# Gate and base of a sparse feed-forward layer: 1,024 tokens per weight pass, and the place of the selection

### Which function is being tuned?

```python
xn = layernorm(x)                                  # x: 8192 tokens x 4096
s = silu(xn @ w_gate.T)                            # w_gate, w_up: 11008 x 4096
idx = top_k(-abs(s), 11008 // 2)                   # per token: the smaller half is set to 0
s[idx] = 0.0
attn = (s * (xn @ w_up.T)) @ w_down.T
base = xn @ W_base.T + b_base                      # 4096 x 4096
w = softmax(xn @ W_gate.T) - sigmoid(xn @ W_thr + b_thr) * 0.125    # 8 experts
w = where(w >= 0, w, 0);  w = w / sum(w)           # divisor 1 where the sum is 0
h = einsum('nd,erd->ner', xn, A_w)                 # 8 experts of rank 16
moe = einsum('ner,ne,eor->no', h, w, B_w) * 2
y = x + attn + base + moe
```

### Which lines change?

Gate and base run once, for all eight token tiles, with one bank of PSUM per tile: a weight piece is used by eight tiles, in pairs of pieces. The first two gate windows are mixed over the tiles in the order FIRST, with 19 weight buffers at the start. All counts move behind gate: beside base (ScalarE 36 of its 64) and beside the first 36 up blocks (28), which ScalarE writes to HBM unmasked. While the other 50 up blocks run, the 36 raw ones are loaded, masked and stored again, two transposed loads of masked s per block, and z, x and bias are added (two of 64 tiles per block: two loads, a store). Down loads the finished z into eight buffers. There is now one buffer for the value that is masked, and three for the counts.

```diff
-NSPILL = 36
-NRES = IT - NSPILL
-DORDER = list(range(NSPILL, IT)) + list(range(NSPILL))
+
+NRAW = 36
+NRES = IT - NRAW
+DORDER = list(range(NRAW, IT)) + list(range(NRAW))
 DSUBS = [(k, min(4, IT - k)) for k in range(0, IT, 4)]
+
+FIRST = [(0, 0), (1, 0), (2, 0), (3, 0), (0, 1), (1, 1), (2, 1), (3, 1),
+         (4, 0), (4, 1), (5, 0), (5, 1), (6, 0), (6, 1), (7, 0), (7, 1)]
+
+MSEQ = []
+for _i in range(IT - NRAW):
+    MSEQ.append((NRAW + _i, False))
+    if _i < NRAW:
+        MSEQ.append((_i, True))
...
-_g = [_flat("g", 4, WL[w] + (HEAD if w == NW - 1 else 0))
-      for w in range(NW) for _ in range(8)]
-_b = [[_flat("b", 4, 512) for _ in range(8)] for _ in range(NO)]
-ITEMS += _g + _g
-J_B = len(ITEMS)
-for _c in range(2):
-    for _o in range(NO):
-        ITEMS += _b[_o] + [("bw", _o, 1, 512)]
+ITEMS += [_flat("g", 4, WL[w] + (HEAD if w == NW - 1 else 0))
+          for w in range(NW) for _ in range(8)]
+for _o in range(NO):
+    ITEMS += [_flat("b", 4, 512) for _ in range(8)] + [("bw", _o, 1, 512)]
...
+NFIRST = 19
+J_N = J_U + 2 * NRAW
 SLOT, USE, PREV = [], [], []
 _cnt, _last = {}, {}
 for _j in range(NITEM):
-    if _j < 10:
+    if _j < NFIRST:
         _s = _j
-    elif _j < J_D:
-        _s = (_j - 10) % 6
+    elif _j < J_N:
+        _s = (_j - NFIRST) % 6
     else:
-        _s = (_j - J_D) % 4
+        _s = (SLOT[J_N - 1] + 1 + _j - J_N) % 4
...
+    sel = [at(f"sel{i}", S0 + 22016 * i, I, F16) for i in range(3)]
+    msk = at("msk", S0 + 66048, I, F16)
...
+            def zx_load(j):
+                hw, m = divmod(j, NM)
+                if j >= 2:
+                    sync.wait_ge(dZV[j % 2], 16 * (j // 2))
+                sync.dma_start(out=zu[j % 2][:, :], in_=z_h[m, hw, :, :]
+                               ).then_inc(dZU[j % 2], 16)
+                if j >= 2:
+                    sync.wait_ge(vZA, j - 1)
+                sync.dma_start(out=xu[j % 2][:, :],
+                               in_=x_h[m * 128:(m + 1) * 128, hw * 512:(hw + 1) * 512]
+                               ).then_inc(dXU[j % 2], 16)
+                if m == 0:
+                    if j > 0:
+                        sync.wait_ge(vZA, j)
+                    sync.dma_start(out=bu[:, :], in_=bb_h[:, hw * 512:(hw + 1) * 512]
+                                   ).then_inc(dBU, 16)
+
+            def raw_load(r):
+                if r >= 2:
+                    sync.wait_ge(dSP[r % 2], 16 * (r // 2))
+                sync.dma_start(out=rw[r % 2][:, :], in_=pt_h[r, :, :]
+                               ).then_inc(dRW[r % 2], 16)
+
+            for i in range(4):
+                sync.wait_ge(dRS[i], 16 * (NRAW // 4))
+            for n in range(4):
+                mst_load(n)
+            raw_load(0)
+            raw_load(1)
+            sync.wait_ge(pU, 2 * NRAW)
+            zx_load(0)
+            zx_load(1)
+            for n, (it, raw) in enumerate(MSEQ):
+                if raw:
+                    sync.wait_ge(vRM, it + 1)
+                else:
+                    sync.wait_ge(vU, 2 * (it - NRAW) + 2)
+                if n + 4 < len(MSEQ):
+                    mst_load(n + 4)
+                if raw and 1 <= it < NRAW - 1:
+                    raw_load(it + 1)
+                if not raw:
+                    for j in range(2 * (it - NRAW) + 2, 2 * (it - NRAW) + 4):
+                        if j < NO * NM:
+                            zx_load(j)
...
+                if j == 0:
+                    gpsimd.wait_ge(dX[0], 16)
+                if j == 8:
+                    gpsimd.wait_ge(dX[1], 16 * 2)
...
+            for e, (m, w) in enumerate(FIRST):
+                if w == 0:
+                    tensor.wait_ge(dXT[m % 2], 16 * (m // 2 + 1))
+                if e >= 8:
+                    tensor.wait_ge(aEV, e - 7)
                 for k in range(KT):
-                    if m == 0 and k % 4 == 0:
+                    if len(ws) <= 8 * w + k // 4:
                         ws.append(next_item())
-                    ins = mm(ps[m][:, :], xw(k, m),
-                             ws[k // 4][:, (k % 4) * 512:(k % 4 + 1) * 512],
+                    ins = mm(ps[e % 8][:, :], xw(k, m),
+                             ws[8 * w + k // 4][:, (k % 4) * 512:(k % 4 + 1) * 512],
...
+            for q in range(2, NW + NO):
+                gate = q < NW
+                n = WL[q] + (HEAD if q == NW - 1 else 0) if gate else 512
+                for s in range(4):
+                    wts = [next_item(), next_item()]
+                    if not gate and s == 3:
+                        wb = next_item()
+                        if q == NW:
+                            tensor.wait_ge(dHT, 16)
+                    for m in range(NM):
+                        if s == 0:
+                            tensor.wait_ge(aEV, 8 * (q - 1) + m + 1)
+                        for kk in range(8):
+                            k = 8 * s + kk
+                            ins = mm(ps[m][:, 0:n], xw(k, m),
+                                     wts[kk // 4][:, (kk % 4) * n:(kk % 4 + 1) * n],
+                                     k == 0, k == KT - 1 and gate)
...
+                        if k == 0:
+                            if it < 4:
+                                tensor.wait_ge(aEV, NEB - 8 + 2 * it + hf + 1)
+                            elif it - 4 < NRAW:
+                                tensor.wait_ge(aUR, 2 * (it - 4) + hf + 1)
+                            else:
+                                tensor.wait_ge(vU, 2 * (it - 4 - NRAW) + hf + 1)
...
+            for o in range(NO):
+                for _ in range(4):
+                    count(n)
+                    n += 1
+                base_out(o, 0)
+                if o % 2 == 0:
+                    count_half(n, 0)
+                base_out(o, 1)
+                if o % 2 == 0:
+                    count_half(n, 1)
+                    n += 1
+            for it in range(NRAW):
+                if n < 4 * ITERS:
+                    count(n)
+                    n += 1
+                if it < 4:
+                    scalar.wait_ge(dZS[it], 16 * 2 * NO)
+                else:
+                    scalar.wait_ge(dRS[it % 4], 16 * (it // 4))
+                for hf in range(2):
+                    scalar.wait_ge(pU, 2 * it + hf + 1)
+                    scalar.copy(out=rst[it % 4][:, hf * 512:(hf + 1) * 512],
+                                in_=ps[2 * (it % 4) + hf][:, :]).then_inc(aUR, 1)
+                scalar.wait_ge(aUR, 2 * it + 2)
+                scalar.dma_start(out=pt_h[it, :, :], in_=rst[it % 4][:, :]
+                                 ).then_inc(dRS[it % 4], 16)
...
+            def zu_store(j):
+                hw, m = divmod(j, NM)
+                scalar.wait_ge(vZA, j + 1)
+                scalar.dma_start(out=z_h[m, hw, :, :], in_=zu[j % 2][:, :]
+                                 ).then_inc(dZV[j % 2], 16)
+
+            for i in range(IT - NRAW):
+                for j in (2 * i, 2 * i + 1):
+                    if j < NO * NM:
+                        zu_store(j)
+                if i < NRAW:
+                    scalar.wait_ge(vRM, i + 1)
+                    scalar.dma_start(out=pt_h[i, :, :], in_=rw[i % 2][:, :]
+                                     ).then_inc(dSP[i % 2], 16)
...
+            def z_add(j):
+                hw, m = divmod(j, NM)
+                z = zu[j % 2]
+                vector.wait_ge(dZU[j % 2], 16 * (j // 2 + 1))
+                vector.wait_ge(dXU[j % 2], 16 * (j // 2 + 1))
+                if m == 0:
+                    vector.wait_ge(dBU, 16 * (hw + 1))
+                di(vector.tensor_tensor(out=z[:, :], in0=z[:, :], in1=xu[j % 2][:, :],
+                                        op=OP.add))
+                dw()
+                vector.tensor_tensor(out=z[:, :], in0=z[:, :], in1=bu[:, :], op=OP.add
+                                     ).then_inc(vZA, 1)
+
+            for n, (it, raw) in enumerate(MSEQ):
+                vector.wait_ge(dMST[n % 4], 16 * (n // 4 + 1))
+                if raw:
+                    vector.wait_ge(dRW[it % 2], 16 * (it // 2 + 1))
+                    vector.tensor_tensor(out=rw[it % 2][:, :], in0=rw[it % 2][:, :],
+                                         in1=mst[n % 4][:, :], op=OP.mult
+                                         ).then_inc(vRM, 1)
+                    continue
+                i = it - NRAW
                 for hf in range(2):
                     vector.wait_ge(pU, 2 * it + hf + 1)
-                    if it % 2 == 0 and hf == 0:
-                        vector.wait_ge(dMST[g % 3], 16 * (g // 3 + 1))
-                    if it < NSPILL:
-                        if it >= 2 and hf == 0:
-                            vector.wait_ge(dSP[it % 2], 16 * (it // 2))
-                        out = spst[it % 2][:, hf * 512:(hf + 1) * 512]
-                    else:
-                        o = (it - NSPILL) * TOK + hf * 512
-                        out = pT[:, o:o + 512]
```

(119 more changed lines are left out.)

443 lines of the change are left out of this document (172 added, 271 removed).

### What did one profiled run look like?

The page is one execution under the profiler, slowest core; times in us unless marked ns, Lnnn a source line. Parts: engine busy times, 40 slices in busy tenths (PEclk is TensorE's granted clock), DMA queues, the critical chain, the costliest instruction groups (busy, mean ns, idle before and its releaser), DMA issues.

```text
span 4583.6 us, 45004 instructions; the slowest of 8 cores (4527.1 to 4583.6 us)
## 1 busy us (share of the span) xinstructions
PE 4142.9 (90%) x18752; PEld 1846.5 (40%) x18752; DVE 980.5 (21%) x943; ACT 816.7 (18%) x657; POOL 481.7 (11%) x849
## 2 busy tenths in 40 slices
PE   4967998987999787989898999999999989889888
PEld 1423444433444333434344444444444434334334
DVE  3110002937500945900000000010000110110011
ACT  0000000965820764850000000000000000000000
POOL 0111111111111111110000000000000000000000
PEclk9988999998999998999999999999999999999999
DMA  8999999999999999999999555555654554554554
GB/s 186 192 187 135 168 173 207 180 192 216 181 182 187 207 197 221 185 196 118 112 94 116 108 93 100 95 94 96 152 105 107 127 115 82 125 120 78 124 124 95
DMA packets 323160, 661.36 MB, mean 144 GB/s; under 512 B 145296, under 2 KB 169872, under 8 KB 318864
## 3 DMA queue, kind: packets, MB, share of 16 engines
q0 software_dynamic: 121568, 432.22, 58.9%
q1 hardware_dynamic: 147248, 151.27, 16.6%
q10 hardware_dynamic: 54144, 75.00, 5.6%
HBM read 971.28 MB, written 88.08 MB: 231 GB/s over the span
## 4 chain that ended last, share of the span: by engine, by line
PE 71%; DMA 22%; SPq 4%; DVE 1%; issue 1%; ACTq 0%; another core or an unknown queue 0%; POOL 0%; DVEq 0%; ACT 0%; POOLq 0%
PE q L369 71%; DMA wst<-wbF 7%; DMA wst<-wgF 6%; SPq L237 3%; DMA wst<-wuF 3%; DMA xr<-x 2%; DMA y<-zb 2%; DMA wst<-wdF 1%; DMA xb<-x 1%; DVE zb L827 0%; DMA zb<-z_scr 0%; DVE lns L622 0%; PE q L423 0%; DVE zb L815 0%
## 5 line engine op out<-in xcount | busy, mean ns | idle before, releaser
L369 PE MATMUL q<-wst,xT 128*128 128x512 f16 (+1 forms) x7616 | 1702.7, 386 | 305.7 <-DMA wst<-wgF 118.9
L369 PEld LDWEIGHTS q<-wst,xT 128*128 128x128 f16 x7616 | 752.6, 100 | 1254.5 <-issue 424.8
L369 PE MATMUL q<-xT,wst 128*128 128x512 f16 x5504 | 1196.3, 381 | 36.0 <-DMA wst<-wuF 34.7
L369 PEld LDWEIGHTS q<-xT,wst 128*128 128x128 f16 x5504 | 540.0, 98 | 692.1 <-issue 48.3
L369 PE MATMUL q<-wst,pT 128*128 128x512 f16 x3200 | 728.7, 388 | 84.1 <-DVE zb L827 76.4
L541 ACT ACTIVATE junkA<-selA,midA 128x5504 int8<-128x5504 f16 x128 | 624.9, 4882 | 224.2 <-DVEq L723 184.4
L369 PEld LDWEIGHTS q<-wst,pT 128*128 128x128 f16 x3200 | 315.9, 99 | 487.6 <-issue 131.4
L369 PE MATMUL q<-wst,pTx 128*128 128x512 f16 x2048 | 461.6, 379 | 0.0
L730 DVE SCALAR_TENSOR_TENSOR junkD<-selD,midD,junkD 128x5504 f16<-128x5504 f16 x64 | 380.9, 5952 | 6.7
L355 POOL DMA_DIRECT2D wst<-wgF x348 | 199.4, 574 | 1241.6 <-PE q L369 1205.2
L369 PEld LDWEIGHTS q<-wst,pTx 128*128 128x128 f16 x2048 | 200.4, 98 | 241.6
(11 more groups left out here) (76 smaller groups left out, 532.7 us busy)
## 6 DMA issues: line engine op xcount, KB each, us to landing
wst<-wgF POOLq DMA_DIRECT2D x332, 512.0 KB, 14.9
wst<-wuF POOLq DMA_DIRECT2D x172, 512.0 KB, 6.8
wst<-wdF POOLq DMA_DIRECT2D x168, 512.0 KB, 6.9
wst<-wbF POOLq DMA_DIRECT2D x128, 512.0 KB, 14.8
msk<-s_scr SPq DMA_DIRECT2D x8, 2752.0 KB, 40.7
ms_scr<-msk SPq DMA_DIRECT2D x8, 2752.0 KB, 18.5
s_scr<-stg ACTq DMA_DIRECT2D x168, 128.0 KB, 12.5
xb<-x SPq DMA_DIRECT2D x8, 2048.0 KB, 12.9
```

What stands on the lines that cost most here:

```text
L369: ins = tensor.matmul(out, lhsT, rhs, start=start, stop=stop)
```

### How fast was the old version?

| what | value |
|---|---|
| time, median of 2 runs | 4793.56 us (4572.19 and 5014.94) |
| the profiled execution's own time | 4585.12 us |
| its span (slowest core; all: 4527.1 to 4583.6) | 4583.6 us |
| TensorE matmul busy, matmuls | 4142.9 us (90%), 18752 |
| VectorE busy | 980.5 us (21%) |
| ScalarE busy | 816.7 us (18%) |
| one ScalarE count over half of the values (128x5504), mean | 4.882 us |
| one ScalarE eviction of a gate bank, mean | 0.595 us |
| bytes moved by DMA on the core | 661.36 MB |
| mean granted TensorE clock, that core | 0.963 |

### Did it help?

The edit saved 3.6% of the run time.

The changed kernel takes 0.9643 of the time of the kernel before, 95% interval 0.9599 to 0.9686; the median of all 11 runs is 4424.73 us, the profiled execution took 4411.43 us with a span of 4,409.9 us. In some executions the cores of one die run at a lower clock and take longer, in either kernel; the ratio leaves them out, and the median of two runs that the table of before gives (4793.56 us) holds one such run.

What follows compares the result with a forecast made beforehand. TensorE was taken to bound the kernel, waiting for data where not busy. From 4,584 us: 341 us less (waits, clock and gaps, down's additions), 40 us more at the start, 85 us more in masked up; 4,370 us, range 4,250 to 4,520 us.

Steps and rivals of the forecast that it cites:

- the price of the masked part of up: Masked blocks of up: 59 us lost by the old stretch with spills, taken as 85 us for the heavier traffic.
- the point from which the sum started: Whole kernel: the sum started from the span of 4,584 us before the change.
- 205 us of waits: Gate and base: 32 matmuls per weight piece remove TensorE's waits for weights, 118.9 us in gate and 86.5 us in base.
- 60 us of clock and gaps: Gate and base: part of the time at lower clock (0.94 mid-gate) and small gaps go too, say 60 us.
- the start gives 40 us back: Start: turning all eight token tiles while weights load, together with two gate windows, costs about 40 us.
- ScalarE's counts cost nothing: Raw up blocks: two counts of 4.9 us and two evictions of 0.6 us just fit a 13.8 us block.
- the additions leave down for a gain of 76 us: Down: TensorE's 76.4 us wait for the eviction standing in line behind DMA-fed additions goes.
- The rival, a chain of one store and one load per block: Masked up: 38 instead of 13.8 us per block over 32 blocks, 770 us more, about 5,050 us; slower by over 2% 0.06.

### Why the time fell by less than forecast

The time fell by 3.6%. Two things are to be explained: what the change gained, and what it gave back in up, which is the main reason why it gained less than forecast.

The main cause of the gain is that the selection left gate. Before the change gate read a 1 MB weight piece for 16 matmuls and the DMA engines were full (share 1.03). While that stream ran beside gate's own stores alone, from 460 to 680 us, matmuls were busy for 220 of 220 us. When the selection's loads and stores of 2,752 KB ran beside it, TensorE waited 84.3 us for gate weights, and the granted clock was 0.94. When the gate pieces of the changed kernel were fetched twice, with no selection beside them, gate kept its length and the ratio was 0.9593, against 0.9643. So in gate the halved weight stream won nothing and the place of the selection did. In base the halving counts: when the base pieces were fetched twice in the changed kernel, beside the whole selection, base took 718 instead of 545 us and the ratio was 0.9996. That it came out at the time of before is chance, as that base was also about 140 us longer than the one before the change (577 us); the run shows that the selection of all eight tiles can stand beside base only with half the weights, and doesn't price the 32 us that base gained. That it was the selection's transfers in gate, and not its counts, is argued from the waits, which were for weights; no run separates the two.

What was given back: while the last 50 blocks of up ran, TensorE waited 136.3 us for the masked product. With the loads, additions and stores of z taken out of this part the wait was 1.3 us and the kernel took 4266.41 us; with plain loads in place of the transposed ones the wait was 31.3 us and the kernel took 4311.19 us. The changed kernel took 4424.73 us. So it is the z work and the transposed loads together. Whether they meet in the DMA engines (share 1.09) or in the issuing queue of SyncE, which waited or issued for 480 of 500 us, is open.

The prediction was 4,370 us, from a span of 4,584 us: gate and base with the start 225 us less, down 76 us less, the masked part 85 us more. Measured were 187 us less, 116 us less and 130 us more, so 174 us in place of 214 us; the median of 4424.73 us lies in the range of 4,250 to 4,520 us. The step that failed is the price of the masked part of up: the prediction put 85 us on it, and it measured 130 us, or 174 us against a masked part without z work. Misses of 38 us in gate and base and of 40 us in down went opposite ways and cancelled, by luck. A second step failed beside it, the point from which the sum started: 4793.56 us, the median of two runs, was the time at hand, and set against it 4,370 us promised 8.8%; the sum started from the span of 4,584 us, 210 us below, and the text did not say so. Point by point:

- That one weight piece per 16 matmuls makes TensorE wait, and that halving the stream wins 205 us of waits and 60 us of clock and gaps: neither mechanism nor size was right. Without the start, which was a term of its own, 265 us were forecast for gate and base, and they gained about 142 us (187 us less the 45 us that were won by 460 us); the sum with the start, 225 us against 187 us, looks near because the start was wrong the other way. After the start, the waits for gate weights came only where the selection ran beside the stream. The stretch from 460 to 680 us of the kernel before already showed this, and the prediction did not use it.
- That the start gives 40 us back, since all eight tiles are turned early: wrong in direction. The wait for turned tiles did grow from 62.2 to 93.1 us, but the old start also waited 34.6 us for weights and 36.6 us for an eviction by 458 us. At 460 us the changed kernel has 1,660 matmuls behind it (639 + 1,021), the kernel before had 1,449 (747 + 702): 211 more, worth 45 us at 0.2155 us.
- That ScalarE's counts cost nothing: right beside the raw blocks of up, where 2,339 matmuls filled 504.5 of 504.5 us. Beside base the prediction gave them no price, and there TensorE waited 46.5 us for evictions, the largest wait in base. Some 27.5 us of it are counts: ScalarE counts 42 us at a stretch before it looks at a bank, began with a wait of 36.2 us for VectorE, and took the first z bank of base only at 1,389.1 us, while TensorE had ended its first window by 1,373.8 us and stood still for 16.1 us. The other 19.0 us are z stores that had not landed: eight banks are now evicted in a group through four z buffers, so the second four wait for the stores of the first. The kernel before, with four banks in a group, waited 1.3 us for evictions of base.
- That the additions leave down for a gain of 76 us: low. Down got 116 us shorter, with the clock at 1.00 instead of 0.97.
- That the masked part of up costs 85 us: this is the term that decided. It was scaled by guess from the old stretch with spills; the wait came to 136.3 us at 19.4 us per block. The scaling has a slip too: the 26 us lost in 220 us stand against 194 us of matmuls, so that 497 us of matmuls lose 66 us and not 59 us. Up grew by 130 us and not by 174 us because it no longer loses the 44 us that it lost before the change (1,233.6 against 1,189.5 us). Without the z work the pace was 13.6 us per block, with plain instead of transposed loads 15.2 us.
- The rival, a chain of one store and one load per block, was named for this place with a period of 38 us. The period was 19.4 us, as the landings were 5.9 to 7.5 us and not 18.2 us. The chain was there, SyncE waited 200.7 of 500 us for z stores, but it was not what had to be removed: with the loads freed from the stores the pace was 20.1 us, the landings were 11.0 us for z and 13.3 us for x, and SyncE spent 461.0 of 500 us issuing.

So of the 304 us that the change saves, gate and base and the start bring 187 us and down 116 us, and up takes 130 us back. With the additions left in down the rest of the change has a ratio of 0.958 (0.9491 to 0.9668): trading down's waits for up's brought nothing that the runs show.

### What carries over to other kernels?

Ask of a full DMA queue what it carries beside the stream that TensorE waits for: a share of 1.03 with weights alone had no gaps, and the same share with the selection beside it had 84.3 us of waits for gate weights. Look for a stretch of the profile with the suspect alone before giving it the blame. Work that is moved from a stage with 76 us of waits into another must be priced there by everything that stage already moves, transposed loads first. When a chain of waits is freed and nothing gets faster, look at what the freed engine does with its time: here SyncE's 200.7 us of waits for stores turned into longer issuing (279.5 to 461.0 of 500 us). And when a run with one part made worse comes out at the old time, compare it stage by stage before saying that it undid the gain: here base was 140 us longer than it was in the kernel before.

### What was not expected of the hardware?

- A cast weight stream at 302 GB/s read per core (190 pieces of 1.049 MB in 660 us) filled the DMA engines on all eight cores (share 1.02 to 1.04) and left no gap in the matmuls.
- Two transposed loads per masked block, beside stores and loads, cost 4.2 us per block against plain loads of the same bytes on the slowest cores (19.4 against 15.2 us) and 2.7 us by the medians of the cores; with the plain ones the DMA engines moved 234 instead of 191 GB/s. Beside weights alone they are cheap: from 3,080 to 3,213 us of the changed kernel the share is 0.58 and TensorE is busy for 132.93 of 133 us.
- A transposed load of 256 KB held the issuing queue of SyncE for 1.1 us at the least; from 2,400 to 2,900 us the mean was 2.9 us in the kernel without z work, 4.1 us in the changed one and 7.1 us in the one whose z loads don't wait for stores. A plain load of the same bytes held it for 0.9 us.
